# Delta mixer: the main loop of every engine runs four units a turn instead of two

### What is the reference?

```python
q, k, v = (silu(dw_causal_conv(x @ W, w)) ...)      # three projections, 4 taps
# chunks of 32: T = (I - strict_lower(-beta k k^T))^-1, then a scan over the chunks
u_i = ui - wi @ S
o_i = qi @ S + attn @ u_i
S = S + ki.T @ u_i
# router: statistics of four candidates (local conv, mid conv, delta rule, v) -> logits
out = rmsnorm(sum_j p_j * candidate_j) @ Wo
```

### What does the change do?

`halves` writes four units out with constant numbers instead of two, and the loop body holds four units instead of two. With 16 units the loop runs 3 times instead of 7, and jumps back 2 times instead of 6. The operations of a unit, their order, their buffers and their waits are the same. `halves` is called by all five engines, so all five programs change alike.

```diff
         def halves(eng, half_of):
 
-            half_of(0, 0)
-            half_of(1, 1)
-            if NU > 2:
-                with eng.Fori(1, NU // 2) as i:
-                    for s in range(2):
-                        half_of(2 * i + s, s)
+            per = min(4, NU)
+            for k in range(per):
+                half_of(k, k % 2)
+            if NU > per:
+                with eng.Fori(1, NU // per) as i:
+                    for k in range(per):
+                        half_of(per * i + k, k % 2)
```

### Where does the old version spend its time?

One profiled execution on the slowest core, in us unless ns is written; L12 is line 12 of the kernel. 1 busy time (PEld: TensorE's weight loads), 2 busy tenths in 40 slices (PEclk: granted clock), 3 DMA queues, 4 the chain that ended last, 5 costly groups with the idle time before them and its releaser, 6 DMA issues. The chain is left out here.

```text
span 5551.7 us, 148110 instructions
## 1 busy us (share of the span) xinstructions
PE 4805.6 (87%) x59944; PEld 3212.1 (58%) x60008; DVE 3347.2 (60%) x6454; ACT 2038.5 (37%) x3690; POOL 510.6 (9%) x458
## 2 busy tenths in 40 slices
PE   5999959989869999999999969987887787766997
PEld 2555524446634458888888847874444444434786
DVE  4655568878868865555555554444665566665444
ACT  2444434446634434444444432221222222222222
POOL 2444400002200000000000000001111111110000
PEclk9999979999989999999999989998998999987999
DMA  2000013410034420000000000001000000000001
GB/s 78 0 0 0 0 50 81 81 33 0 0 63 76 76 61 0 0 0 0 0 0 0 0 1 0 0 0 27 17 17 20 20 20 20 20 11 1 0 0 30
DMA packets 72596, 111.33 MB, mean 20 GB/s; under 512 B 7280, under 2 KB 36176, under 8 KB 71888
## 3 DMA queue, kind: packets, MB, share of 16 engines
q1 hardware_dynamic: 71552, 105.63, 9.2%
q10 hardware_dynamic: 720, 0.67, 0.0%
HBM read 82.07 MB, written 4.72 MB: 16 GB/s over the span
## 5 line engine op out<-in xcount | busy, mean ns | idle before, releaser
L1547 DVE SCALAR_TENSOR_TENSOR large_f<-large_qk_ps,large_e 128x512 f32<-128x512 f32 x257 | 177.8, 692 | 437.5 <-ACT large_e L1507 437.5
L1394 PE MATMUL large_o_ps<-large_v,large_A 128*128 128x65 f32 x3072 | 395.6, 278 | 4.1
L1394 PEld LDWEIGHTS large_o_ps<-large_v,large_A 128*128 128x128 f32 x3072 | 362.1, 191 | 38.3 <-issue 10.8
L499 ACT ACTIVATE latent_probs<-latent_ring 128x1024 f32<-128x1024 f32 x192 | 186.1, 1021 | 222.5 <-PE latent_ring L386 222.5
L1558 DVE TENSOR_TENSOR large_A<-large_scores,large_mask 128x768 f32<-128x768 f32 x256 | 242.9, 949 | 7.3 <-PE large_scores L1394 7.3
L584 DVE TENSOR_REDUCE latent_part<-latent_ring 128x8 f32<-128x1024 f32 x132 | 154.9, 1215 | 149.0 <-PE latent_ring L362 149.0
L2016 PE MATMUL delta_wide_bank<-delta_xT,delta_wtap 128*128 128x512 f32 x408 | 214.2, 656 | 30.2 <-DVE delta_outs L2406 19.5
L1394 PE MATMUL large_scores<-large_f 64*128 64x256 f32 (+1 forms) x2048 | 238.2, 349 | 0.0
L1505 ACT ACTIVATE large_neg<-large_qk_ps 128x512 f32<-128x512 f32 x257 | 153.4, 597 | 217.6 <-PE large_qk_ps L1394 217.6
L1394 PEld LDWEIGHTS large_scores<-large_f 64*128 64x128 f32 x2048 | 181.3, 186 | 86.1 <-issue 74.3
L1516 ACT COPY large_yT<-large_yT_ps 128x256 f32<-128x256 f32 x256 | 95.3, 372 | 357.1 <-PE large_yT_ps L1455 357.1
(11 more groups left out here) (501 smaller groups left out, 11120.1 us busy)
## 6 DMA issues: line engine op xcount, KB each, us to landing
ffn_b_gB<-ffn_b_route SPq DMA_DIRECT2D x16, 2048.0 KB, 15.4
ffn_d_gB<-ffn_d_route SPq DMA_DIRECT2D x16, 2048.0 KB, 15.8
delta_prod<-delta_v_f SPq DMA_DIRECT2D x272, 70.0 KB
weights_in_turn<-F_w_dram SPq DMA_DIRECT2D x2, 2048.0 KB, 11.0
out_dram<-x SPq DMA_DIRECT2D x1, 4096.0 KB, 15.9
consts<-const_dram ACTq DMA_DIRECT2D x1, 514.5 KB, 3.6
weights_in_turn<-B_w1T_dram SPq DMA_DIRECT2D x1, 512.0 KB, 3.8
weights_in_turn<-B_w3T_dram SPq DMA_DIRECT2D x1, 512.0 KB, 4.6
```

Of the source, the lines that this page charges most:

```text
L499: act.activation(probs[u][:, 8 * p:8 * p + 8, :], pair(T_SLOT[u][p]), ACT.Exp, scale=SCALE).then_inc(expd.sem, 1)
L1394: return pe.matmul(out, lhsT, rhs, start=start, stop=stop, **k)
L1547: vec.scalar_tensor_tensor(f[:, p % 2, :], QK[:], 0.0, e[:, p % 2, :], ALU.max, ALU.add).then_inc(f_ready.sem, 1)
```

### What were the times without the change?

| | before |
|---|---|
| device time, median of 3 | 5557.9 us |
| the profiled execution's own time | 5553.46 us |
| its span in the profile | 5551.7 us |
| TensorE matmul busy | 4805.6 us (87%) |
| VectorE busy | 3347.2 us (60%) |
| ScalarE busy | 2038.5 us (37%) |
| granted TensorE clock, mean | 0.946 of full speed |

### What was predicted before the run?

TensorE was taken to set the delta stage's pace, alternating with VectorE. Four fewer jumps at a net 1 us each took 5557.9 us down by 4 to 5554 us, range 5540 to 5570 us.

### What happened to the run time?

New time over old: 1.0042, so close to no change.

With the change the kernel takes 5578.66 us, the median of 5 runs (5572.56 to 5589.7), against 5549.32 us for the kernel before (median of 5, 5546.2 to 5559.55). The ratio over the runs is 1.0042, 95% interval 1.0023 to 1.0061: slower by some 0.4%, 13 to 34 us (the two medians lie 29.3 us apart, the two profiled executions 24.8 us). The time before stands here as 5549.32 us, not as the 5557.9 us of its first three runs.

What follows compares the result with a forecast made beforehand.

Steps and rivals of the forecast that it cites:

- a jump shows as 2.2 us of idle time of TensorE: Ahead of the transposes opening a unit: 13.4 us idle over six cases; four fewer give back 9 us if all on the path.
- the net gain of 1 us for each jump: At unit openings: a jump's idle time partly covers a 2.37 us wait for VectorE, leaving 4 us gain in all.
- straight code is no faster than the loop: Delta stage: units 1 and 2, without jumps, take 74.8 and 75.0 us; units 3 to 14 take 74.1 us each.
- The step that failed: Inside the units, between small matmuls: TensorE's larger idle time, 111.4 us in 87 pieces, was expected to stay with straight code.
- The way to the other side: Loop units: a body twice as long brings more stalls, 1.5 us more in each of 14 units, about 5579 us.
- Within 0.3%: Whole kernel: time changes by no more than 0.3%, chance 0.74; faster or slower by more, 0.13 each.

### Why was the prediction wrong?

The forecast was 5554 us, no change that counts, in a range of 5540 to 5570 us; measured were 5578.66 us, 0.4% slower than before.

The main cause: TensorE gets its program in packets of 256 instructions, and where it runs through one before the next has come it stands idle, for up to 2.9 us at a time. The time of a unit, 67.5 to 81.3 us on average for the same work, hangs on where in the unit the packets' edges fall. One burst of 128 small matmuls (delta_V x delta_nkb_t) marks the place, by how many of them are left behind its gap. With two units in the loop body the edge fell with 28 and 9 left, where the units of a turn took 76.4 and 71.9 us. With four in the body it fell with 91, 72, 52 and 33 left, where the units took 71.7, 75.1, 79.0 and 79.5 us. That this is the cause is shown by moving the places alone: 112 idle instructions ahead of TensorE's loop of four took the changed kernel from 5578.66 to 5528.11 us, 64 ahead of the loop of two took the kernel before from 5553.54 to 5666.74 us, and 256, one full period, left the units of the loop of two at their 76.2 and 71.2 us. That the gaps are waits for instructions is shown by the transfers: in all eight kernels traced every gap inside these units, 683 of them, ended 1.2 to 1.7 us after an instruction packet had ended. It is all TensorE's: with only its loop in fours the kernel took 5575.67 us, with only the other engines' loops in fours 5552.39 us, each against 5553.54 us.

Point by point:

- That a jump shows as 2.2 us of idle time of TensorE, and that four fewer give back 9 us of such idle time, was right: it went from 13.4 to 4.8 us. So was the net gain of 1 us for each jump, as far as the waits show it. The unit after a jump has no wait of 2.37 us for VectorE's reading of the convolutions; with four jumps fewer that wait came 13 times instead of 9 and grew by 4.1 us. The jump's own net is then 4.5 us in all, where 4 us were forecast.
- That straight code is no faster than the loop fits the units written out: the first four took 313.2 us together instead of 312.8 us. It was not a clean comparison, neither here nor in the forecast. The gaps lie at other places in the third and fourth unit (21 left and none, where the kernel before has 28 and 9). And of the two units that the forecast took for it, unit 2 already stood in the loop. Its mean of 74.1 us over twelve units hid two kinds, 76.4 and 71.9 us.
- The step that failed: "The larger idle time [...] lies inside the units, between small matmuls, and I expect straight code to keep it." With it the sum put the times of the units, jumps aside, at no change. The idle time among the small matmuls rose from 120.4 to 136.5 us in the stage, and units 4 to 14 took 836.4 us instead of 818.7 us. More than its amount, its place counted. All gaps together, the jumps' among them, came to 148.6 us before and 149.8 us after. In the kernel before, the gap of each second unit stood just ahead of TensorE's wait for ScalarE's `h` and covered it (0.6 us or less of it was left); in the kernel after it does not, and the wait is about 2.2 us in every unit.
- The way to the other side was named, and its time came out: that odd and even units owe their pace to where the stalls fall, and that at 1.5 us more a unit the kernel would take 5579 us. Its reason was half right, and the agreement to 1 us is luck: the longer body was to bring more stalls, but they came to the same sum at other places, and the 5579 us started from 5557.9 us, 8.6 us above the median of all five runs of the kernel before. The trace of before held more than the forecast made of it. Units of 69 to 73 us and of 75 to 80 us in turn, for the same work, with gaps at the same counts of matmuls in every turn, meant that any shift of TensorE's program could move the stage by tens of us either way. "Within 0.3%" at 0.74 could not stand on that.

The covered wait is seen in the timelines of TensorE (start, length, operation, idle before). The kernel before, unit 9:

```profile
4472.97 0.21 PE L2016 MATMUL delta_chain_bank<-delta_Q,delta_Vt 32*32 32x32 f32 x1 [1.44 <-issue]
4473.73 2.85 PE L2016 MATMUL delta_wide_bank<-delta_h,G_rw 128*128 128x512 f32 x6 [0.55 <-ACT delta_h L2276]
```

The kernel after, unit 10:

```profile
4546.70 0.45 PE L2017 MATMUL delta_chain_bank<-delta_Q,delta_Vt 32*32 32x32 f32 x30 [1.54 <-issue]
...
4555.38 1.50 PE L2017 MATMUL delta_chain_bank<-delta_Q,delta_Vt 32*32 32x32 f32 x128
4559.18 2.85 PE L2017 MATMUL delta_wide_bank<-delta_h,G_rw 128*128 128x512 f32 x6 [2.30 <-ACT delta_h L2277]
```

Before, 1.44 us of gap and 0.55 us of wait stand together ahead of the logits' matmuls; after, the gap has been paid in earlier bursts (1.54 us in this one) and the wait is paid in full, 2.30 us. Over the stage that wait grew from 16.8 to 34.7 us. It tells the changed kernel from the kernel before, and not fast kernels from slow ones: with 112 idle instructions ahead of the loop of four it was 32.0 us, and the kernel was still faster than the one before, since its gaps without the pad came to 108.5 us.

The account of the stage, in TensorE's time: the waits for ScalarE +19.8 us, busy time +10.5 us (975.5 to 986.0 us), gaps +1.2 us, the waits for VectorE -5.9 us; together +25.6 us of 25.8 us.

The clock does not explain the loss. Windows over the whole stage (length, busy us of TensorE, granted clock, share of DMA, GB/s), the kernel before, the kernel after, and the kernel with only TensorE's loop in fours:

```profile
3744.85:5005.38 1260.53, 975.50 (x32098) 0.90 0.08 19
```

```profile
3742.61:5028.89 1286.28, 986.02 (x32098) 0.89 0.08 19
```

```profile
3741.22:5017.86 1276.64, 971.74 (x32098) 0.91 0.08 19
```

The last one had the higher clock, 0.91 against 0.90, and less busy time than the kernel before, and its stage was still 16 us longer, 16.4 us of it waits for ScalarE. The busy time was 10.5 us more in the one profile of the changed kernel and 3.8 us less in this one. What part of the 10.5 us is the clock's stays open.

What stays open: the time by place was not taken apart in full. It goes with the sum of a unit's gaps: 4.2 us of gaps in units of 67.5 us, 10.0 us in units of 75.1 us, 13.5 us in units of 80.5 and 81.3 us. But these 9.3 us more of gaps stand beside 13 to 14 us more of time; busy time and the waits that a gap covers or not make up the rest, and no run separates them. The exact net cost of a jump is open too: no two units that differ by a jump alone were measured.

### What carries over to other kernels?

When the units of a loop do the same work but alternate in time, and the idle time of the busiest engine stands at the same instruction counts in every turn, look whether each such gap ends at one same distance behind an instruction packet. If so, the loop's pace hangs on where its program is cut for fetching; unrolling, peeling or any edit ahead of the loop shifts those places, and can cost or bring more than what it was made for. Before crediting an unrolled loop, count how many instructions one unit has beyond a whole number of such stretches, and see where the gaps of the present loop fall, how much they come to in each unit, and which waits they cover. A measured change of half a per cent in such a kernel says little about the edit itself: repeat it with a pad ahead of the loop. A pad of 112 instructions ahead of the loop of four here gave a kernel 0.5% faster than the one before, a pad of 64 ahead of the loop of two one 2.0% slower.

### What did the runs show of the hardware?

- TensorE's instructions arrived in packets of 16 KB, 16 a unit, each taking 0.9 to 1.6 us, and some 95 of 100 started 3.35 us or more after the one ahead. A burst of 256 instructions (128 small matmuls and their weight loads) ran in 1.3 to 1.6 us when nothing interrupted it; the gap at a packet's edge inside the burst delta_V x delta_nkb_t was 1.5 to 2.8 us at 9 to 105 matmuls left.
- In the units of the loops of all eight kernels each of 683 gaps of TensorE that no other engine explains, up to unit 14, ended 1.2 to 1.7 us after an instruction packet had ended. The 36 gaps at a loop's jump ended 1.7 to 1.9 us after one.
- Idle semaphore increments on TensorE's queue, run once, were not free: the openings behind 64, 112, 192 and 256 of them were 8.4, 15.8, 28.1 and 37.9 us, 0.13 to 0.15 us for each.
- Units 2 to 14, the same work each time, took from 65.5 us to 82.4 us in these kernels, pads left out.
